# Three pieces moved within the order of the full chunks of a fused linear-attention and feed-forward kernel

### What does this kernel compute?

```python
def _feature_map(t, omega):
    return jnp.exp(jnp.einsum('bhnd,dm->bhnm', t, omega) - 0.5 * jnp.sum(t * t, axis=-1, keepdims=True))

def attn(x):
    q, k, v = heads(x @ Wqkv + bqkv)
    q_prime, k_prime = _feature_map(q, omega), _feature_map(k, omega)
    denominator = jnp.einsum('bhnm,bhm->bhn', q_prime, jnp.sum(k_prime, axis=2))[..., None]
    k_v = jnp.einsum('bhnm,bhnd->bhmd', k_prime, v)
    numerator = jnp.einsum('bhnm,bhmd->bhnd', q_prime, k_v)
    return merge_heads(numerator / (denominator + 1e-06)) @ Wout + bout

def ffn(x):
    pooled = x.reshape(*x.shape[:-1], 512 // 64, 64).sum(axis=-2)
    return jnp.einsum('bsd,od->bso', x, weight) + pooled @ disha

x = _layernorm(x + attn(x))
return _layernorm(x + ffn(x))
```

### Which lines change?

Only the text of ORDER is changed; every piece keeps its work. The fourth attention transpose AT3' moves back from behind WO2' to behind KV10'. The first half of the next query projection, QP0., moves back behind KF12' and KV11'. NM4 moves forward, ahead of the first half of FF0. KF0 moves forward, ahead of the last half of VP1. QF11 and KF3 change places. The orders of ScalarE, VectorE and GpSimd follow from the same text.

```diff
 ORDER = """
 KP0. KF7' Z0' KP0 QN' KF8' KV6' FF1'. KV7' FF1' AT2' KF9' KV8' KP1. NM6' Z1' KP1 KF10' NM7' WO2'. KV9'
-WO2' AT3' QF0 KF11' KP2. KV10' KP2 QP0. KF12' KV11' QF1 QP0 WO3'. KV12' QF2 KF13' WO3' YT2' KP3. KF14'
+WO2' QF0 KF11' KP2. KV10' AT3' KP2 KF12' KV11' QP0. QF1 QP0 WO3'. KV12' QF2 KF13' WO3' YT2' KP3. KF14'
 QF3 KP3 KV13' QF4 KF15' QP1. KV14' QF5 KN QF6 QP1 FF2'. QF7 KV15' FF2' KFIN0' VP0. YT3' KFIN1' VP0 NM0 QP2. Z2'
-QP2 FF3'. NM1 FF3' VP1. AT0 NM2 Z3' VP1 QF8 KF0 NM3 WO0. KF1 QF9 WO0 KV0 KF2 VP2. AT1 KV1 QF10 VP2 KF3
-QF11 WO1. QF12 YT0 KV2 QF13 WO1 QF14 QP3. KF4 QF15 XS QP3 KV3 VP3. VP3 KV4 FF0. KF5 YT1 NM4 FF0 KV5 KF6
+QP2 FF3'. NM1 FF3' VP1. AT0 NM2 Z3' KF0 VP1 QF8 NM3 WO0. KF1 QF9 WO0 KV0 KF2 VP2. AT1 KV1 QF10 VP2 QF11
+KF3 WO1. QF12 YT0 KV2 QF13 WO1 QF14 QP3. KF4 QF15 XS QP3 KV3 VP3. VP3 KV4 NM4 FF0. KF5 YT1 FF0 KV5 KF6
 NM5
 """
```

### What does the profiler show before the change?

The page is one execution under the profiler, slowest core; times in us unless marked ns, Lnnn a source line. Parts: engine busy times, 40 slices in busy tenths (PEclk is TensorE's granted clock), DMA queues, the critical chain, the costliest instruction groups (busy, mean ns, idle before and its releaser), DMA issues.

```text
span 2514.4 us, 54598 instructions
## 1 busy us (share of the span) xinstructions
PE 2376.0 (94%) x21000; PEld 1323.5 (53%) x21000; DVE 1935.5 (77%) x3896; ACT 1271.5 (51%) x2305; POOL 464.3 (18%) x522
## 2 busy tenths in 40 slices
PE   5888999999999999999999999999999999997887
PEld 2444555555555555555555555555555555554443
DVE  5556778787778878787787877878877887877786
ACT  2434555555555555555555555555555555554443
POOL 2010212221111222121222111122212122211111
PEclk9999999999999999999999999999999999999998
DMA  5222332332332332233233233323323323322221
GB/s 173 66 63 69 94 93 70 102 94 67 97 90 80 88 103 76 78 94 93 70 102 95 70 93 90 85 83 102 83 72 103 88 68 102 96 70 61 62 80 43
DMA packets 158929, 214.11 MB, mean 85 GB/s; under 512 B 19312, under 2 KB 119760, under 8 KB 154448
## 3 DMA queue, kind: packets, MB, share of 16 engines
q1 hardware_dynamic: 158672, 210.63, 30.0%
HBM read 74.24 MB, written 33.55 MB: 43 GB/s over the span
## 4 chain that ended last, share of the span: by engine, by line
PE 77%; DVE 10%; issue 5%; ACT 4%; SPq 2%; DMA 1%; POOL 1%; DVEq 0%; ACTq 0%; POOLq 0%
PE bank_a L437 23%; PE bank_y L437 20%; PE bank_x L437 13%; PE bank_qf L535 4%; PE bank_kf L481 4%; PE bank_x L572 4%; PE kv_ps L507 2%; DVE k_feat_lo L776 2%; PE bank_nm L555 2%; SPq L356 2%; ACT k_feat L629 1%; PE kv_ps L513 1%; DVE nm_f L816 1%; PE bank_a L450 1%; PE bank_nm L560 1%
## 5 line engine op out<-in xcount | busy, mean ns | idle before, releaser
L629 ACT ACTIVATE k_feat<-bank_kf 128x512 f32<-128x512 f32 x512 | 305.7, 597 | 245.7 <-PE bank_kf L481 245.1
L776 DVE TENSOR_TENSOR k_feat_lo<-k_feat 128x512 bf16<-128x512 f32 x512 | 372.1, 727 | 74.4 <-ACT k_feat L629 70.6
L638 ACT ACTIVATE q_feat<-bank_qf 128x512 f32<-128x512 f32 x512 | 305.1, 596 | 129.7 <-PE bank_qf L535 120.3
L783 DVE TENSOR_TENSOR q_feat_lo<-q_feat 128x512 bf16<-128x512 f32 x512 | 347.5, 689 | 27.1 <-ACT q_feat L638 24.6
L899 POOL TENSOR_TENSOR rstd<-mean_var,minus_half 128x1 f32<-128x1 f32 x128 | 82.4, 643 | 1269.1 <-DVE mean_var L854 1269.1
L880 POOL TENSOR_TENSOR xt_lo<-xt_f,xt_hi 128x512 f16<-128x512 f32 x132 | 167.0, 1294 | 448.4 <-DVE xt_hi L680 431.3
L886 POOL TENSOR_TENSOR rows<-rows,bias_out 128x512 f32<-128x512 f32 x128 | 173.9, 1360 | 315.7 <-DMA rows<-x 307.8
L481 PE MATMUL bank_kf<-omega_s,stack_k 98*128 98x128 f16 x2048 | 200.7, 220 | 19.1 <-DMA stack_k<-half_norm 10.4
L481 PEld LDWEIGHTS bank_kf<-omega_s,stack_k 98*128 98x128 f16 x2048 | 146.1, 98 | 113.2 <-issue 26.3
L507 PE MATMUL kv_ps<-v_both,k_feat 128*128 128x65 f16 (+1 forms) x2048 | 182.2, 190 | 11.8 <-DVE k_feat_lo L776 10.5
L654 ACT ACTIVATE at_hi<-bank_x 128x512 f16<-128x512 f32 x112 | 66.9, 597 | 248.5 <-PE bank_x L572 248.4
(11 more groups left out here) (163 smaller groups left out, 5202.9 us busy)
## 6 DMA issues: line engine op xcount, KB each, us to landing
xt_f<-xt SPq DMA_DIRECT2D x33, 1024.0 KB, 5.0
stack_k<-t_hi_k SPq DMA_DIRECT2D x256, 128.0 KB, 2.4
rows<-x SPq DMA_DIRECT2D x128, 256.0 KB, 2.9
out<-rows SPq DMA_DIRECT2D x128, 256.0 KB, 2.0
stack_q<-t_hi_q SPq DMA_DIRECT2D x240, 128.0 KB, 2.4
stack_k<-t_lo_k SPq DMA_DIRECT2D x128, 128.0 KB, 2.4
stack_q<-t_lo_q SPq DMA_DIRECT2D x120, 128.0 KB, 2.4
stack_k<-t_hi_q SPq DMA_DIRECT2D x16, 128.0 KB, 3.1
```

The costliest lines, as they stand in the source:

```text
L629: nc.scalar.activation(k_feat[:, i % 2, :], bank_kf[:, :], ACT.Exp, scale=1.0 / WS).then_inc(S["k_exp"], 1)
L638: nc.scalar.activation(q_feat[:, 2 * pair:2 * pair + 2, :], bank_qf[:, :].rearrange("p (e n) -> p e n", e=2), ACT.Exp, scale=1.0 / WS).the ...
L776: v.tensor_tensor(k_feat_lo[:, u, :], k_feat[:, u, :], k_feat_hi[:, u, :], ALU.subtract).then_inc(S["kfl"], 1)
L783: v.tensor_tensor(q_feat_lo[:, at, :], q_feat[:, at, :], q_feat_hi[:, at, :], ALU.subtract).then_inc(S["qfl"], 1)
```

### How long did it take before?

| | |
|---|---|
| time, median of 3 runs | 2515.36 us (2514.74 to 2518.56) |
| profiled execution: time, span | 2516.29 us, 2514.4 us |
| TensorE matmul busy | 2376.0 us, 94% of the span |
| VectorE busy | 1935.5 us, 77% |
| ScalarE busy | 1271.5 us, 51% |
| GpSimd busy | 464.3 us, 18% |
| granted TensorE clock, mean | 0.99 |
| chain that ended last | PE 77%, DVE 10%, issue 5%, ACT 4% |
| 300 to 620 us: PE busy | 315.55 of 320 us |

### What was predicted before the run?

TensorE was taken to bound the kernel where the change acts; 24 us for two waits plus 3 for the exchange less 7 for new waits gave 20 us less, 2495 us, between 2483 and 2508 us.

### What happened to the run time?

Slower: a run takes 0.61% more time than it did.

| | before | after |
|---|---|---|
| time, median of 6 runs | 2515.05 us (2511.88 to 2518.57) | 2531.34 us (2526.79 to 2535.04) |
| ratio to before | | 1.0061, 95% interval 1.0046 to 1.0076 |
| span of the profiled execution | 2514.4 us | 2530.4 us |
| PE busy, 300 to 2200 us | 1871.89 us | 1850.44 us |
| DVE busy, whole span | 1935.5 us | 1979.1 us |

The change made the kernel slower by 16.3 us, 0.6%. All instructions are the same; only their order differs. From 300 to 2200 us, where the change acts, the granted TensorE clock is 1.00 on the mean in both profiles (0.99 in two of six parts after), so the clock can explain only a small part of the difference.

The account below looks back on a forecast made before the run.

Parts of the forecast that it names:

- TensorE is the bound, and two waits can be won: TensorE, busy 315.55 of 320 us from 300 to 620 us: only small waits winnable, AT3' 0.47 and NM5 0.39 us.
- The 24 us for the two waits: On TensorE, the waits of AT3' and NM5 both go: 0.86 us a slot, 24 us in 28 slots.
- 13 us for the transposes: On TensorE, AT3' gets about 2 us of matmuls ahead of it, so its 0.47 us wait goes.
- 3 us for the exchange: QF11 ahead of KF3 shortens weight-load waits behind bank_qf, perhaps 0.1 us a slot, 3 us in all.
- whose move had been put at nothing: Running KF0 earlier, ahead of the last half of VP1, should cost nothing.
- the two losses forecast: New waits of QP0. and KV5 on TensorE, 0.1 to 0.2 us each, together about 0.25 us a slot, 7 us.
- A new wait of the next query projection, QP0., for the low part of AT3': QP0. reached near 948.1 us, bank needed until AT3' low part ends near 948.2: wait of 0.1 to 0.2 us.
- KV5 waits 0.1 to 0.2 us longer, as KF5's slow low part now stands behind NM4's division: On VectorE, KF5's 1.54 us low part follows NM4's division, so KV5 may wait 0.1 to 0.2 us longer.
- The strongest way to the other side: Both new waits 0.6 us each, 34 us in 28 slots against 27 won: 2522 us; slower overall had chance 0.06.

### Why was the prediction wrong?

The prediction was 2495 us, a gain of 20; the kernel took 2531.34 us, a loss of 16 (ratio 1.0061, interval 1.0046 to 1.0076).

**Main cause.** The numerators of the fifth group, NM4, run 2 us earlier on TensorE, so VectorE does their sum and division ahead of the low part of the sixth group of key features, KF5, while GpSimd is in an unbroken run of four subtractions for xt_lo (the low part of the input) and one bias addition, 926.92 to 933.20 us in one slot (one pass through the changed order) of the trace after. There the denominators' instruction, den, takes 0.63 us instead of 0.17, the division, attn, 1.10 instead of 0.42 and KF5's low part 1.75 instead of 0.68: 2.2 us more in a row. The low part ends at 933.76 us; TensorE, which had ended its six feed-forward matmuls at 932.28, begins KV5, the product of these key features with the values, at 933.81. This wait totals 40.9 us in 25 slots, against 0.4 us before. Two runs show the cause from both sides: with NM4 alone put back the wait was 0.4 us and the kernel took 2493.45 us; with NM4 left forward and GpSimd's run cut to one subtraction no such wait was left, and the changed order was 21 us faster than the old order with the same cut (2475.01 against 2495.96).

**TensorE is the bound, and two waits can be won: right.** The wait of the fourth attention transposes, AT3' (11.6 us from 300 to 2200), is gone, the wait of the last numerators, NM5, fell from 7.4 to 0.4 us, and the weight-load wait behind bank_qf, which the exchange of QF11 and KF3 was to shorten, fell from 31.9 to 21.0 us.

**The sizes of these gains: partly off.** The 24 us for the two waits took NM5's 0.39 us in every slot, though it was listed in 19 of 26; the totals, 11.6 and 7.4 us in 26 slots, give 20 us in 28 as an estimate. On the other side the moves other than NM4's had been priced at 13 us for the transposes and 3 us for the exchange, and with NM4 put back they won 22. One reason can be KF0, the first group of key features, whose move had been put at nothing: this wait of the weight load before the change is in no list of a run with KF0 moved, though KF0 was not moved alone.

```profile
PEld bank_kf L481 <- ACT k_feat L629: 11.1, 26, 0.4
```

With GpSimd's run cut short the change gained 21 us, close to the forecast 20. That is a coincidence: in the old order with that cut NM5's wait was 0.6 us already, so most of it was not there to be won, and neither of the two losses forecast came.

**A new wait of the next query projection, QP0., for the low part of AT3': too dear.** It was priced at 0.1 to 0.2 us a slot. The trace after lists a wait of this kind once, 0.2 us, and only for the weight load. The forecast had QP0. reached near 948.1 us and the low part done near 948.2. Before the change QP0. began at 948.36 in the slot that the prediction read; less the transposes' wait of 0.47 us and with the two pieces now ahead of it, 0.48 us from 949.65 to 950.13, that is 948.4. The 948.1 come out with the first of the two alone.

**KV5 waits 0.1 to 0.2 us longer, as KF5's slow low part now stands behind NM4's division: the step that failed.** The piece was named and its size was off by about ten: 40.9 / 25 = 1.6 us a slot. The 1.54 us of KF5's low part before the change were taken as a property of that instruction, though the other instructions of the same line took about 0.68. It was a property of the moment: GpSimd was busy. That NM4's instructions would be stretched in that moment too was not reckoned with: from the start of the sum to the start of the next instruction they took 2.39 us (929.62 to 932.01), and those of NM5, behind GpSimd's run, 1.25 (936.00 to 937.25); the low part was still stretched behind them. The timeline of GpSimd beside that of VectorE, before the change, had shown it: GpSimd was busy from 922.34 to 928.89 us, the stretched low part ran from 926.23 to 927.77, and NM4's moved place lies about 2 us ahead of its old one.

**The strongest way to the other side** was priced as two new waits of 0.6 us, 2522 us. One of the two came, 1.6 us long, and the time was 2531.34 us.

**Is it VectorE's order or GpSimd?** KV5's wait needs both. With GpSimd's run cut to one subtraction and the bias addition, and the changed order kept, KV5 did not wait. With VectorE taking KF5 before NM4 and GpSimd's run left whole, KV5's wait fell to 4.2 us, but the statistics and the final scaling behind them came late, two other waits of 10.1 and 7.1 us came up, and the time was 2517.57 us, not clear of the time before (ratio 1.0009, interval 0.9998 to 1.002). So a changed place of KF5 in VectorE's queue takes KV5's wait away, but with GpSimd's run whole only putting NM4 back brought the time down, to 2493.45 us.

**What is stretched.** Under GpSimd's run in that slot of the changed kernel the instructions that read both their tensors from SBUF (attn from nm_f and den, 1.10 us, k_feat_lo from k_feat and its high half, 1.75) and the tensor_scalar den (0.63) are late; those with one operand in PSUM (v_both 0.69, nm_f 0.42) and the reciprocal (0.20) are not. The ends fit with GpSimd's instructions: its subtractions begin at 928.41, 929.53 and 930.64 and the bias addition at 931.75; den ends at 930.71, just behind one such change, and attn, whose short time is 0.42, ends at 932.09, 0.34 us behind the next; the low part, whose short time is 0.68, ends at 933.76, 0.56 us behind the end of the bias addition. So each seems to wait for the GpSimd instruction in flight and then to run at its own speed; that reading is by times only, and spans on GpSimd are rough. The Trainium skill, "SBUF — State Buffer", section "Who interferes with whom", says that a VectorE instruction with two SBUF inputs contends with a GpSimd instruction that reads SBUF, that copy, cast and tensor_scalar can in the modes with two ports, and that the one that comes later blocks for the whole of the other. By that rule attn and the low part should be late, den can be, and the PSUM readers should not, and this trace agrees: 1.75 against 0.68 us for the two-input subtraction. That den ran in a mode with two ports no row here shows.

### What carries over to other kernels?

A duration in a row belongs to its moment: where one instruction of a group takes twice as long as the others (1.54 against 0.68 us), look for what runs beside it before moving work to that place. When a piece is moved on the engine that bounds the kernel, lay the timelines of all the other engines side by side at its new place, for its helpers move too, and price them with the times that hold there. Of a change with several moves, one can hide the worth of the rest: here one move, that of NM4, lost 38 us and the others won 22.

### What was not expected of the hardware?

GpSimd was busy for only 18% of the span, and from 300 to 2200 us no wait of TensorE names it; yet its subtractions went with lost time already before the change. With three of four of them left out the old order took 2495.96 instead of 2515.05 us, KF5's low part 0.69 instead of 1.54 us, and NM5's wait for the numerator sum fell from 7.4 to 0.6 us. How much of these 19 us is the stretching alone wasn't separated. GpSimd seems to pay as well, again by times only: in the changed kernel's slot the first of its four subtractions, which starts at 926.92 us beside a VectorE subtraction that runs from 926.75 to 927.44, took 1.54 us, the next three 1.16 each.
